# A Mamba-2 layer on one core: a new deal of the projection tiles, a buffer of its own for D times x, and half of the x copies moved to ScalarE

## The edit

Four things. In the second half of a group the B and C tiles are no longer in neighbouring units, and the x and gate tiles are dealt anew. D times x has a buffer `dx` of its own, in place of `cv` and `sg_out`, so those two no longer wait for its store. The first half of an x tile's transposes is copied out of `p_xb` by ScalarE (`take_x`), behind the square and ahead of `y_hi`; the DVE copies the second half as before, and both halves of B and C. TensorE runs both banks of a projection ahead of both halves of `segment`, where the first half of `segment` stood between them. With it, the four steps of `split_wo` on DVE follow each other.

```diff
 PLAN = [[("x", 0)], [("g", 0)], [("x", 1)], [("g", 1)], [("x", 2)], [("g", 2)], [("x", 3)], [("g", 3)],
-        [("B", 0)], [("C", 0)], [("x", 0)], [("g", 0), ("x", 1)], [("g", 1)], [("x", 2), ("g", 2)],
+        [("B", 0)], [("g", 0)], [("C", 0)], [("x", 0), ("g", 1)], [("x", 1)], [("x", 2), ("g", 2)],
         [("x", 3)], [("g", 3)]]
...
+        dx = sb("dx", [P, L])
...
             def tap0(t):
...
-                if t.target:
-                    ge(act, s_dxst, t.x.times(16))
...
-            def skip_term(t, dst):
+            def skip_term(t):
 
                 ge(act, s_dpar, t.x + 1)
                 ge(act, s_silu, t.n + 1)
-                if not t.target:
-                    ge(act, s_dxst, t.x.times(16))
-                act.activation(dst[:], xT[:], ACT.Copy,
+                ge(act, s_dxst, t.x.times(16))
+                act.activation(dx[:], xT[:], ACT.Copy,
                                scale=d_par[:, t.target % 2, t.i:t.i + 1]).then_inc(s_dx, 1)
+
+            def take_x(t, b):
+
+                ge(act, s_xb, t.n.times(2) + (b + 1))
+                ge(act, s_xdt, unit(t.g, (t.target - 1) * C))
+                act.activation(x_tm[:, t.target % 2, 4 * b:4 * b + 4, t.i * P:(t.i + 1) * P], xb_bank(t, b),
+                               ACT.Copy).then_inc(s_xbv, 1)
...
                     square(g, u)
+                    for t in conv_before(g, u):
+                        if t.kind == "x":
+                            take_x(t, 0)
                     y_hi(U)
...
                     if u % C == 1:
-                        split_wo(g, u // C, (0, 1))
-                        for t in before:
-                            take_xb(t, 0)
-                        split_wo(g, u // C, (2, 3))
+                        split_wo(g, u // C, (0, 1, 2, 3))
...
-                    if u % C != 1:
-                        for t in before:
+                    for t in before:
+                        if t.kind != "x":
                             take_xb(t, 0)
...
                     if now:
                         project(now[0], 0)
+                        project(now[0], 1)
                     if more:
                         segment(g, u + 1, 0)
-                    if now:
-                        project(now[0], 1)
-                    if more:
                         segment(g, u + 1, 1)
```

More of the change, by code:

```diff
@@ L452, in store_gate, with store_x @@
                 sp.dma_start(dst, sg_out[:].rearrange("p (c l) -> p c l", c=C)).then_inc(s_sgst, 16)
-            def store_x(t, src):
+            def store_x(t):
                 n = fixed((t.g * 2 + t.target) * (C * P * 2 * CH) + CH + t.i * P)
@@ L458, in store_x @@
                 dst = at(sgx_d, n, [[2 * CH, P], [P * 2 * CH, C], [1, P]])
-                sp.dma_start(dst, src[:].rearrange("p (c l) -> p c l", c=C)).then_inc(s_dxst, 16)
+                sp.dma_start(dst, dx[:].rearrange("p (c l) -> p c l", c=C)).then_inc(s_dxst, 16)
             def load_gate(g, u):
@@ L540, in _ @@
                 if first[t.T.base - 2].kind == "x":
-                    store_x(first[t.T.base - 2], sg_out)
+                    store_x(first[t.T.base - 2])
             for t in tiles_of_unit(0, 0):
@@ L545, in _ @@
                 if t.kind == "x":
-                    store_x(t, sg_out)
+                    store_x(t)
             store_gate(first[-1])
@@ L564, in body @@
                     for t in (x_before(g, u - 1) if u else [] if is_first(g) else x_before(g - 1, UNITS - 1)):
-                        store_x(t, cv)
+                        store_x(t)
                     if u == 1:
@@ L866, in _ @@
                     if t.kind == "x":
-                        skip_term(t, sg_out)
+                        skip_term(t)
             act.preload_act_table(ACT.Exp)
@@ L915, in body @@
                     for t in x_before(g, u):
-                        skip_term(t, cv)
+                        skip_term(t)
                     if is_last(g) and u > C:
```

## The program it belongs to

```python
proj = hidden_states @ in_proj_w.T
gate = proj[..., :INTER]
hBC = proj[..., INTER:INTER + CONV_DIM]
dt = proj[..., INTER + CONV_DIM:]
...
hBC = jax.nn.silu(jnp.transpose(xc, (0, 2, 1)))      # xc: causal convolution of hBC, 4 taps
x = hBC[..., :INTER].reshape(Bz, L, H, P)
Bm = hBC[..., INTER:INTER + G * N].reshape(Bz, L, G, N)
Cm = hBC[..., INTER + G * N:].reshape(Bz, L, G, N)
...
D_residual = D[None, None, :, None] * x
x_dt = x * dt[..., None]
...
Gm = jnp.einsum('bclhn,bcshn->bclsh', Cch, Bch)
M = Gm * jnp.transpose(Lmat, (0, 2, 3, 4, 1))        # Lmat: exp of the segment sums
Y_diag = jnp.einsum('bclsh,bcshp->bclhp', M, xch)
states = jnp.einsum('bclhn,bclhp->bchpn', B_decay, xch)
...
Y_off = jnp.einsum('bclhn,bchpn->bclhp', Cch, states) * state_decay[..., None]
y = (Y_diag + Y_off).reshape(Bz, L, H, P) + D_residual
...
y = y * jax.lax.rsqrt(var + EPS) * norm_w
y = y * jax.nn.silu(gate)
return y @ out_proj_w.T
```

## The kernel as it stood

| | before |
|---|---|
| time, median of 3 runs | 1857.45 us (1856.09 to 1860.32) |
| the profiled execution: time; span | 1858.68 us; 1856.9 us |
| TensorE matmul busy | 1740.6 us, 94% |
| DVE busy | 1419.7 us, 76% |
| ScalarE busy | 1168.6 us, 63% |
| GpSimd busy | 1244.1 us, 67% |
| mean granted clock of TensorE | 0.986 of full speed |
| ScalarE table loads (L903, half of them) | 162.9 us, 127 of 1283 ns |
| DVE copies of x from PSUM | 124, about 682 ns each |

### Profiler output for the unedited kernel

How to read it: one execution, slowest core, us unless ns; L and a number is a source line. 1 busy time by engine, 2 the same in 40 slices (tenths; PEclk the granted TensorE clock), 3 DMA queues, 4 the chain that set the end, 5 groups by cost and what they waited for, 6 DMA issues and landing times. The chain is left out here.

```text
span 1856.9 us, 29042 instructions
## 1 busy us (share of the span) xinstructions
PE 1740.6 (94%) x10246; PEld 1317.2 (71%) x10372; DVE 1419.7 (76%) x1590; ACT 1168.6 (63%) x1528; POOL 1244.1 (67%) x1238
## 2 busy tenths in 40 slices
PE   6789999999999999999999998999999999999895
PEld 4567767777677777777677776777677776777674
DVE  7769786887769887787859878697877878697654
ACT  4357666667557666666657666676666676676542
POOL 5327666687658766586666876587756877588563
PEclk9899999999999999999999999999999999999898
DMA  3335434554446444454444544454444543455331
GB/s 116 108 109 179 134 133 134 145 174 149 138 121 185 141 149 145 130 174 147 131 143 142 177 130 131 139 175 142 156 139 132 179 144 129 137 184 171 116 115 68
DMA packets 214867, 264.14 MB, mean 142 GB/s; under 512 B 17377, under 2 KB 153697, under 8 KB 214724
## 3 DMA queue, kind: packets, MB, share of 16 engines
q1 hardware_dynamic: 214724, 262.28, 45.6%
HBM read 190.01 MB, written 72.22 MB: 141 GB/s over the span
## 5 line engine op out<-in xcount | busy, mean ns | idle before, releaser
L1222 PE MATMUL pa<-xn_hi,w_hi 128*128 128x512 f32 x1160 | 491.1, 423 | 29.2 <-DVE m_t L987 16.8
L1222 PE MATMUL pa<-xn_hi,w_lo 128*128 128x512 f32 x1160 | 460.0, 397 | 0.0
L1222 PE MATMUL pa<-xn_lo,w_hi 128*128 128x512 f32 x1160 | 459.9, 396 | 0.0
L958 DVE SCALAR_TENSOR_TENSOR cv<-raw,w_par,cv 128x1023 f32<-128x1023 f32 (+2 forms) x240 | 380.3, 1585 | 67.0 <-ACT cv L767 58.3
L600 POOL TENSOR_TENSOR w_lo<-w_raw,w_hi 128x512 fp32r<-128x512 f32 x144 | 201.3, 1398 | 229.7 <-issue 117.3
L647 POOL TENSOR_TENSOR yg_lo<-yg,yg_hi 128x512 fp32r<-128x512 f32 x128 | 192.3, 1502 | 206.2 <-ACT yg_hi L798 206.2
L1222 PEld LDWEIGHTS pa<-xn_hi,w_hi 128*128 128x128 f32 x1160 | 220.7, 190 | 61.6 <-issue 15.8
L1222 PEld LDWEIGHTS pa<-xn_hi,w_lo 128*128 128x128 f32 x1160 | 218.9, 189 | 52.6
L1222 PEld LDWEIGHTS pa<-xn_lo,w_hi 128*128 128x128 f32 x1160 | 219.8, 189 | 46.6 <-issue 0.2
L752 ACT ACTIVATE raw<-pa 128x512 f32<-128x512 f32 x160 | 92.8, 592 | 213.7 <-PE pa L1222 213.7
L777 ACT ACTIVATE xT<-cv 128x1024 f32<-128x1024 f32 x72 | 76.3, 1059 | 224.1 <-DVE cv L958 220.6
(11 more groups left out here) (201 smaller groups left out, 3277.7 us busy)
## 6 DMA issues: line engine op xcount, KB each, us to landing
sgx_in<-sgx_d SPq DMA_DIRECT2D x128, 512.0 KB, 3.7
eb<-e_d SPq DMA_DIRECT2D x112, 512.0 KB, 4.3
w_raw<-w_in SPq DMA_DIRECT2D x145, 260.0 KB, 4.0
sgx_d<-sg_out SPq DMA_DIRECT2D x68, 512.0 KB, 5.6
sgx_d<-cv SPq DMA_DIRECT2D x60, 512.0 KB, 3.5
wo_raw<-w_out SPq DMA_DIRECT2D x16, 1032.0 KB, 6.2
acc<-hidden SPq DMA_DIRECT2D x4, 512.0 KB, 5.0
seg_r<-seg_d SPq DMA_DIRECT2D x128, 6.0 KB
```

The source lines that it names most:

```text
L958: dve.scalar_tensor_tensor(out=cv[:, j:L], in0=raw[:, 0:L - j], scalar=w_par[:, t.slot, 3 - j:4 - j], in1=cv[:, j:L], op0=ALU.mult, op1=AL ...
L1222: ins = pe.matmul(out, a, b, start=first and i == 0, stop=last and i == n - 1)
```

## A guess before measuring

The prediction took TensorE, 94% busy with short waits, to bound the kernel where the change acts. It summed 1857 + 129 of new waits - 30 of savings = 1956 us, put the likeliest case at 1943 us, range 1900 to 1975.

## On the chip

The edit cost 8.4% of the run time.

The changed kernel takes 2013.63 us (median of 4 runs, 2012.06 to 2014.09) against 1858.43 us for the kernel before on the same chip: a ratio of 1.0839, 95% interval 1.0823 to 1.0855, so 155 us slower. The forecast was 1943 us, within 1900 to 1975: the direction came, the size did not.

The account below looks back on a forecast made before the run.

Parts of the forecast that it names:

- TensorE's second transposes will wait for ScalarE, 129 us in all: ScalarE empties the bank behind exp, table load and square: new waits, 83 us in first halves, 46 in second halves.
- the 0.9: Unit 13, no taps ahead of the square: ScalarE's copy ends near 733.6 us against 732.73, a wait of 0.9.
- Waiting does not let ScalarE catch up later: ScalarE's chain starts at the x projection's end, through taps and silu, so unit 3's 2.6 us wait recurs later.
- About 30 us are saved elsewhere: Mask wait (16.8 us) mostly goes, most of C's silu wait (8.4), some 10 from output weights' split and spaced B, C.
- The time forecast for savings alone, about 1832 us: Other side: lighter DVE and free cv bring taps and square forward over 2 us a unit, only savings left; faster 0.11.
- The sum, 129 less 30, is about 99 us: TensorE's new waits of 129 us less savings of 30 us, set on 1857 us to give 1956 us.
- The path has no other price than the waits: Unwritten assumption on TensorE: the sum 1857 + 129 - 30 counts only new waits and savings.
- The forecast sum of 1956 us: Whole kernel: 1857 us plus 129 us of new TensorE waits less 30 us of savings.
- The likeliest case is 13 us under the sum, as some waits may overlap: 1943 us against 1956: some new waits swallow old ones twice counted or fall in units where the chain shortens.

## Looking back

### Why the loss was larger than forecast

The main cause is the place of one copy. TensorE transposes each x tile in two halves through one PSUM bank. ScalarE, not the DVE, now copies the first half out, and does it behind exp, a table load and the square, so that TensorE waits for the bank before the second half: 111.1 us in 60 waits. With only that edit on the kernel before, the kernel took 115 us longer than before; with the copies all back on the DVE and everything else changed, it took 1853.5 us against 1853.5, no loss at all. With the copy on ScalarE but 1.9 us earlier, ahead of the table load and the square, 48 of the 155 us were left. What put the time outside the forecast range is a second price of those waits, the lower clock of TensorE behind some of them: the same matmuls took some 60 us longer.

Point by point, what was forecast and what came:

- *TensorE's second transposes will wait for ScalarE, 129 us in all.* Right in mechanism and near in size: 111.1 us over 60 waits. It was read off the old timelines, by laying the end of the square plus a copy against the start of the second transposes. Unit by unit it was rougher, and the near sum is in part luck. For each of the four units of a first half 2.6 us was forecast, and 3.62, 1.30, 1.29 and 2.50 came. For a second half three times 0.9 and once 3.9 were forecast, and 0.71, 2.32, 0.19 and 2.75 came. The square at 732.36 us of the kernel before, from which the 0.9 was read as that of a unit 13 with no taps ahead of it, belongs to unit 12; that kernel's unit 13 transposes no x tile. And taps do stand ahead of that square: the silu at 726.59 us had waited 2.51 us for them.
- *Waiting does not let ScalarE catch up later.* Right. In the unit after an x tile its chain starts with the end of the taps, and these start from the x tile's projection, so it moves along with TensorE: the 60 waits recur in every group, and in one of them ScalarE worked from 643.72 to 652.30 us almost without a pause while TensorE waits for it at the end.
- *About 30 us are saved elsewhere.* This step failed in its mechanism, though its size looks good: that is luck. In the changed kernel the other waits of TensorE, apart from those for the x copies and for B's bank, fell by some 37 us. But with only the moved copy on the kernel before, 101.3 us of new waits raised the idle time by 78.7 us, so 22.6 us of old waits went without any of the parts that were to save: TensorE came later to them. The waits for the mask (16.8 us) and for silu of C (8.4 us) did go. But with the copies on the DVE, where nothing hides such a saving, nothing was saved; the rest of the change made the time 0.9993 of before: the wait of TensorE for the gate tile's copy out of PSUM had grown from 9.6 to 29.5 us. The new deal puts x ahead of g in a second unit of the half group, and the gate tile's copy then stands on ScalarE behind that unit's silu of x, which waits for the taps. With the old deal in its place and TensorE's new order kept (and the copies still on the DVE), that wait was 6.1 us and the kernel 0.9% faster. So TensorE's order and the buffer for D times x were worth 0.9% together, and the new deal of the tiles gave it back. The time forecast for savings alone, about 1832 us, does not follow from its own terms either (1857 less 30 is 1827), and 1853.5 came.
- *The sum, 129 less 30, is about 99 us.* As a sum of idle time it came out: TensorE's idle time grew by some 95 us. Errors cancelled in it: the wait for the copy was 18 us smaller and the fall of other waits 7 us larger, and a wait of 22.1 us for the B tile's bank, with its copy now behind the whole split of the output weights, was not in the sum.
- *The path has no other price than the waits.* This is the step that put the time outside the range; it was never written as a term, and it was worth some 60 us. The same matmuls were busy for 1791.6 us in place of 1740.6, and 8.6 us more with the missing records, at a mean granted clock of 0.955 in place of 0.986. Behind one wait of 3.15 us for B's bank the clock was 0.50 for 5.63 us, with a matmul every 0.43 us and not 0.23; behind one of 2.74 us for ScalarE's copy it was 0.55 for 3.48 us. When the waits were filled with 532 matmuls of no use, the clock was 0.979 and the kernel 24 us faster with more work to do. The forecast sum of 1956 us, from idle time alone, would have been 2016 us with these 60 us, against the 2013.6 measured.
- *The likeliest case is 13 us under the sum, as some waits may overlap.* The overlap was real, the 22.6 us above, but it is the same time as most of the saving that had already been taken off. The deduction went the wrong way, as the term left out was larger.

What stays open: why one wait of TensorE is followed by a spell at the lower clock and another of like length is not (3.15 us before 731.57 us was, 3.62 us before 626.37 us was not), and so how the 60 us divide among the waits. The kernel with the moved copy alone was busy for 31 us longer than before, the whole change for 60.

### What to carry to other kernels

Moving a small operation to an engine with more idle time is decided by the place in that engine's order, not by its busy share. Lay the end of what will stand ahead of it against the moment at which the next engine needs the result, and try the places between the table loads: here 1.9 us of order were worth over 100 us. The saving has to be measured with the cost taken away, as both can be the same time. On a kernel that TensorE bounds, price a new idle time twice, once for its length and once for the slower clock that may follow it (here some 60 us on top of 95). And a wait that a new order removes has to be checked against the wait that comes next: when B's copy was put back to its early place, 22.1 us of waiting went and 21.4 came back under other names.

### What the runs showed of the hardware

TensorE kept busy with matmuls of no use made this kernel faster: 1987.2 us with 532 more of them, against 2013.6 us (1.071 and 1.084 of the kernel before on the same chip), the granted clock 0.979 against 0.955. The copy of 512 columns from PSUM took ScalarE 0.58 us and the DVE 0.68 us, so the slower kernel even had the faster copy.
